# Cross attention with float32r score parts, two heads stacked in TensorE's row halves, and row maxima taken over two banks at a time

**Profiler page.** One profiled execution on the slowest core, in us unless ns is written; L12 is line 12 of the kernel. 1 busy time (PEld: TensorE's weight loads), 2 busy tenths in 40 slices (PEclk: granted clock), 3 DMA queues, 4 the chain that ended last, 5 costly groups with the idle time before them and its releaser, 6 DMA issues. The chain is left out here.

```text
span 3457.3 us, 66202 instructions
## 1 busy us (share of the span) xinstructions
PE 2909.1 (84%) x17320; PEld 1603.3 (46%) x17321; DVE 2269.4 (66%) x7762; ACT 1816.1 (53%) x3180; POOL 311.9 (9%) x133
## 2 busy tenths in 40 slices
PE   6887599898989898989896577768888679999999
PEld 4666233232323232323232455534444368888887
DVE  3555688787868787878785577767777533333333
ACT  5667266665656565656563366745555332222222
POOL 1122000000000000000000477600000000000000
PEclk9999599999989999999998788879999799999999
DMA  6777914333333342423334344443322410000000
GB/s 219 281 264 263 212 41 75 69 72 72 72 72 72 62 81 52 77 63 72 72 72 96 106 151 140 146 116 84 80 81 74 127 37 24 25 24 25 24 29 26
DMA packets 142386, 324.09 MB, mean 94 GB/s; under 512 B 53832, under 2 KB 82040, under 8 KB 136312
## 3 DMA queue, kind: packets, MB, share of 16 engines
q1 hardware_dynamic: 137323, 305.84, 34.3%
q0 software_dynamic: 4752, 14.76, 1.3%
HBM read 200.32 MB, written 112.84 MB: 91 GB/s over the span
## 5 line engine op out<-in xcount | busy, mean ns | idle before, releaser
L861 DVE CUSTOM_DVE_ANT_0 cross_junk<-bank,cross_mask_max 128x400 bf16<-128x400 f32 x2121 | 1095.5, 573 | 257.8 <-issue 136.3
L845 ACT ACTIVATE cross_probs<-bank 128x512 f32<-128x512 f32 (+1 forms) x1664 | 864.7, 602 | 459.5 <-PE bank L785 458.7
L722 PE MATMUL bank<-cross_k_stack,cross_q_stack 96*128 96x401 bf16 (+1 forms) x2122 | 733.6, 350 | 53.6 <-DMA cross_v_aug<-scratch_v 26.5
L785 PE MATMUL bank<-cross_q_stack,cross_k_stack 99*128 99x512 bf16 (+1 forms) x1664 | 648.8, 390 | 98.7 <-issue 98.7
L722 PEld LDWEIGHTS bank<-cross_k_stack,cross_q_stack 96*128 96x128 bf16 x2122 | 207.4, 99 | 666.8 <-DVE cross_mx L861 554.3
L802 PE MATMUL bank<-cross_probs,cross_v_aug 128*17 128x512 f32 (+1 forms) x3328 | 438.8, 599 | 7.5 <-ACT cross_probs L845 7.5
L1830 ACT ACTIVATE expert_h<-bank 128x512 f32<-128x512 f32 x192 | 114.9, 600 | 437.3 <-PE bank L1764 437.2
L785 PEld LDWEIGHTS bank<-cross_q_stack,cross_k_stack 99*128 99x128 bf16 (+1 forms) x1664 | 167.0, 100 | 283.5 <-issue 137.9
L1525 DVE CUSTOM_DVE_ANT_0 self_junk<-bank,causal_q 128x128 bf16<-128x128 f32 (+3 forms) x534 | 245.4, 488 | 67.2 <-PE bank L1399 32.5
L1508 ACT ACTIVATE self_probs<-bank 128x256 f32<-128x256 f32 (+3 forms) x512 | 196.9, 442 | 128.9 <-PE bank L1475 126.6
L1399 PE MATMUL bank<-self_k_stack,self_q_stack 96*128 96x128 bf16 (+3 forms) x534 | 168.0, 324 | 36.8 <-DMA self_vs<-scratch_vs 18.8
(11 more groups left out here) (192 smaller groups left out, 4046.6 us busy)
## 6 DMA issues: line engine op xcount, KB each, us to landing
cross_k_stack<-scratch_k SPq DMA_DIRECT2D x216, 200.1 KB, 7.3
scratch_k<-prep_k_part SPq DMA_DIRECT2D x48, 400.2 KB, 5.1
cross_v_aug<-scratch_v SPq DMA_DIRECT2D x36, 442.0 KB, 11.2
prep_ctx_sb<-ctx_t SPq DMA_DIRECT2D x9, 1601.0 KB, 8.3
prep_mask_b<-mask POOLq DMA_DIRECT2D x9, 1601.0 KB, 7.0
cross_mask_max<-scratch_mask SPq DMA_DIRECT2D x36, 400.2 KB, 3.2
cross_mask_exp<-scratch_mask SPq DMA_DIRECT2D x9, 1601.0 KB, 15.2
scratch_v<-prep_v_aug SPq DMA_DIRECT2D x8, 1768.0 KB, 8.7
```

Source lines behind the costliest of these rows:

```text
L722: mm(bank[:, 0:w], q_stack[0:PARTS, h, tt * P:(tt + 1) * P], k_stack[0:PARTS, h, lo:lo + w], start=True, stop=True).then_inc(m_sems[0], 1)
L785: mm(bank[0:r, :], k_stack[0:ROWS, h, j * P:j * P + r], q_stack[0:ROWS, h, :], start=not masked, stop=True, skip_group_check=masked).then_ ...
L845: act.activation(probs[0:r, step % 2, hh, :], bank[0:r, :], ACT.Exp).then_inc(s_sems[1], 1)
L861: dve.tensor_tensor_reduce(junk[:, (mr.n + mr.before) % 2, 0:w], bank[:, 0:w], mask_max[:, tt, lo:lo + w], 1.0, -FLT_MAX, ALU.add, ALU.max ...
```

**Old kernel.**

| what | value |
|---|---|
| median of 3 runs | 3461.58 us (3454.21 to 3466.86) |
| profiled execution, its span | 3457.3 us |
| 0 to 430 us (preparation) | PE busy 315.90 us, DVE 235.56, ACT 241.81, DMA share 0.76 |
| 520 to 1900 us (cross attention) | 1380 us: PE busy 1226.90 us, DVE 1080.69, ACT 858.20, granted clock 0.95, DMA share 0.37 |
| 2800 to 3457 us (experts) | 657 us: PE busy 620.58 us, DVE 255.45, ACT 166.56 |

**Reference program.**

```python
q = split_heads(layernorm(x) @ W_q.T + b_q)          # (8, 16, 512, 16)
k = split_heads(ctx @ W_k.T + b_k)                   # (8, 16, 1601, 16)
v = split_heads(ctx @ W_v.T + b_v)
scores = einsum('bhqd,bhkd->bhqk', q, k) / sqrt(16)
scores = where(mask, scores, -1e9)
attn = softmax(scores, axis=-1)
out = einsum('bhqk,bhkd->bhqd', attn, v)             # then merged heads @ W_o.T + b_o
x = x + out
x = x + ffn_block(layernorm(x))
```

**Modification.**

- Keys and queries are split into two float32r parts instead of three bf16 parts. A head's stack has 50 rows: three blocks of 16 and two rows for the shift. Two heads are stacked, in partitions 0 to 49 and 64 to 113, so that their score matmuls use different halves of the array's rows.
- The row maxima go by units of two banks: the same 400 keys of two heads. One plain `tensor_reduce` reads both banks. There are 32 units a group instead of 64 chunks, on 2 double banks instead of 3 single ones. The bias of the mask is now added by TensorE, and only where a batch (or the next) is masked.
- TensorE's order: scores and chunks alternate between the halves; the first three scores of a step are issued ahead of the product with v of the step before, across the ends of groups as well. The scores have 3 banks instead of 4.
- ScalarE now copies the output bank and puts all shift rows in place (float32 transposes of two heads at once); VectorE keeps the maxima and the normalisation.
- In the preparation the casts and subtractions for the third parts fall away; the scratch for k and q is float32.

The core of the diff; of the cross attention only the new lines are shown.

```diff
+KP = KEYS + 1
+CHUNKS = ((0, 402), (402, 400), (802, 400), (1202, 400))
 NCH = len(CHUNKS)
+RH, RK, SHIFT = 64, 3 * DK + 2, 32
+HI_AT, LO_AT, LAST_AT = 0, DK, SHIFT + 2
+PAIRS = H // 2
 Q_BLOCKS = ((0, 2, 4), (1, 5), (3,))
...
+        q_stack = sb("q_stack", [P, PAIRS, S], F32R)
         ctx_sb = sb("ctx_sb", [P, 2, KT, KEYS])
-        kf = sb("kf", [P, KT, KEYS])
-        k_part = sb("k_part", [P, KT, 3, KEYS + KEYS % 2], BF16)
+        kf = sb("kf", [P, KT, KP])
+        k_part = sb("k_part", [P, KT, 2, KP], F32R)
         v_aug = sb("v_aug", [P, NG, NKT, HG * VW])
...
-                def key_part(t, part):
-                    if part == 0:
-                        act.wait_ge(s_sems[1], b * S_U + (NCH * (t + 1) + N_S))
-                        act.wait_ge(k_stored[t], b * K_STORE + K_STORE)
-                    else:
-                        act.wait_ge(ksub, b * (2 * KT) + (2 * t + part))
-                    act.activation(k_part[:, t, part, 0:KEYS], kf[:, t, :], ACT.Copy).then_inc(kcast, 1)
+                def keys_high(t):
+                    act.wait_ge(s_sems[1], b * S_U + (NCH * (t + 1) + N_S))
+                    act.wait_ge(k_stored[t], b * K_STORE + K_STORE)
+                    act.activation(k_part[:, t, 0, :], kf[:, t, :], ACT.Copy).then_inc(k_hi_ready, 1)
...
+                def keys_low(t):
+                    dve.wait_ge(k_hi_ready, b * KT + (t + 1))
+                    dve.tensor_tensor(k_part[:, t, 1, :], kf[:, t, :], k_part[:, t, 0, :].bitcast(F32), ALU.subtract)\
+                        .then_inc(k_lo_ready, 1)
...
+UNITS = [(pair, tt, c) for tt in range(TT) for pair in range(2) for c in range(NCH)]
+TURN, NATURAL_STEP, ROWS_STEP = NKT - 3, 3, NKT - 2
+EXTRA_STEPS = (0, 2, 5, 7, 9, NKT - 2)
+def units_begun(j):
+    return (1 if j in EXTRA_STEPS or j == NATURAL_STEP else 0) + 2
+AHEAD = sum(units_begun(j) for j in range(TURN, NKT))
+NATURAL_AT = sum(units_begun(j) for j in range(NATURAL_STEP))
+def first_unit(j):
+    if j >= TURN:
+        return sum(units_begun(i) for i in range(TURN, j))
+    return AHEAD + sum(units_begun(i) for i in range(j)) - (1 if j > NATURAL_STEP else 0)
+assert first_unit(TURN - 1) + units_begun(TURN - 1) == len(UNITS)
...
+    G_M, G_S = len(UNITS) + 1, NKT * HG + 2
     M_U, S_U = NG * G_M, NG * G_S
     PV_STEPS = NG * NKT
+    M_FIRST, S_BEFORE = len(UNITS) + AHEAD, 2
+    S_FIRST = S_BEFORE + HG - 1
...
+        m_units = [psum[:, i * 1024:(i + 1) * 1024].rearrange("p (e n) -> p e n", e=2) for i in range(2)]
+        s_banks = [psum[:, i * 512:(i + 1) * 512] for i in range(4, 7)]
+        pv = psum[:, 7 * 512:8 * 512]
         ident_f, ident_b = consts["identf"], consts["identb"]
+        k_stack = sb("k_stack", [P, PAIRS, KP], F32R)
...
+        def half(hh):
+            return slice((hh % 2) * RH, (hh % 2) * RH + RK)
...
             def load_group(b, g):
                 rows = slice(g * HG * DK, (g + 1) * HG * DK)
+                for part, blocks in ((0, (HI_AT, LO_AT)), (1, (LAST_AT,))):
+                    keys = scr["k"][part, b, rows, :].rearrange("(r e d) n -> e d r n", r=2, e=2)
+                    for e in range(2):
+                        for block_at in blocks:
+                            at = e * RH + block_at
+                            sp.dma_start(k_stack[at:at + DK, 2 * g:2 * g + 2, :].bitcast(F32), keys[e])\
+                                .then_inc(kqv_dma[g], 16)
+                sp.dma_start(q_stack[:, 2 * g:2 * g + 2, :].bitcast(F32).rearrange("p r n -> p (r n)"),
                              scr["q"][b, :, g, :]).then_inc(kqv_dma[g], 16)
                 sp.dma_start(v_aug[:, g].rearrange("p j h c -> p (j h c)"), scr["v"][b, :, g, :])\
                     .then_inc(kqv_dma[g], 16)
...
+            def chunk(unit, at, g, e, masked, full=None):
+                pair, tt, c = UNITS[at]
+                lo, w = CHUNKS[c]
+                out = unit[:, e, 0:w]
+                if masked:
+                    mm(out, ident_b, mask_max[:, tt, lo:lo + w], start=True, stop=False, skip_group_check=True)
+                ins = mm(out, q_stack[half(e), 2 * g + pair, tt * P:(tt + 1) * P],
+                         k_stack[half(e), 2 * g + pair, lo:lo + w], start=not masked, stop=True,
+                         skip_group_check=masked)
+                if full is not None:
+                    ins.then_inc(full, 1)
+            def both(mr, at, g, masked):
+                unit = mr.acquire()
+                chunk(unit, at, g, 1, masked)
+                chunk(unit, at, g, 0, masked, m_sems[0])
+            def score(sr, g, hh, j, masked):
+                r, bank = min(P, KEYS - P * j), sr.acquire()
+                if masked:
+                    for tt in range(TT):
+                        mm(bank[0:r, tt * P:(tt + 1) * P], mask_exp[:, tt, j * P:j * P + r], ident_b,
+                           start=tt == 0, stop=False, skip_group_check=True)
+                mm(bank[0:r, :], k_stack[half(hh), 2 * g + hh // 2, j * P:j * P + r],
+                   q_stack[half(hh), 2 * g + hh // 2, :], start=not masked, stop=True,
+                   skip_group_check=masked).then_inc(s_sems[0], 1)
+            def shift_rows(sr, groups):
                 pe.wait_ge(neg_ready, groups + 1)
+                for pair in range(2):
+                    bank = sr.acquire()
                     for tt in range(TT):
+                        rows = neg_nat[:, tt, 2 * pair:2 * pair + 2, :].bitcast(F32).rearrange("p h c -> p (h c)")
+                        last = tr(bank[:, tt * P:(tt + 1) * P], rows, ident_f)
+                    last.then_inc(s_sems[0], 1)
+            def rows_in_place(sr, n, groups):
+                pe.wait_ge(rows_ready, 2 * (groups + 1))
+                sr.wait_released(n)
...
+            def products(b, g, sr, j):
                 r = min(P, KEYS - P * j)
+                sr.wait_released(sr.n - (HG - 1))
                 if j == 0:
                     pe.wait_ge(pv_copied, b * NG + g + 1)
...
+            def next_scores(sr, mr, g, j, units, at, masked):
+                score(sr, g, 0, j, masked)
+                unit = mr.acquire()
+                chunk(unit, at, units, 1, masked)
+                score(sr, g, 1, j, masked)
+                chunk(unit, at, units, 0, masked, m_sems[0])
+                score(sr, g, 2, j, masked)
+                unit = mr.acquire()
+                chunk(unit, at + 1, units, 1, masked)
+                return unit, at + 1, units
...
+            def heads_of_batch(b, opened, masked):
+                sr = later_ring(pe, s_banks, s_sems, S_U, S_FIRST, b)
+                mr = later_ring(pe, m_units, m_sems, M_U, M_FIRST, b)
                 if masked:
+                    pe.wait_ge(mask_max_dma, 16 * b + 16)
                     pe.wait_ge(mask_exp_dma, 16 * b + 16)
                 for g in range(NG):
+                    for j in range(NKT):
+                        score(sr, g, HG - 1, j, masked)
+                        unit, at, units = opened
+                        chunk(unit, at, units, 0, masked, m_sems[0])
+                        units, at = (g + (2 if j >= TURN else 1)) % NG, first_unit(j)
+                        if j == TURN:
+                            pe.wait_ge(kqv_dma[units], b * KQV + (KQV * (2 if g + 2 >= NG else 1)))
+                            if masked and g == NG - 2:
+                                pe.wait_ge(mask_max_dma, 16 * b + 32)
+                        if j == NATURAL_STEP:
+                            natural(mr, b * NG + g)
+                        elif j in EXTRA_STEPS:
+                            both(mr, at, units, masked)
+                            at += 1
+                        if j == NKT - 1:
+                            rows_in_place(sr, sr.n - 1, b * NG + g + 1)
+                            if masked and g == NG - 1:
+                                pe.wait_ge(mask_exp_dma, 16 * b + 32)
+                        after = (g, j + 1) if j < NKT - 1 else ((g + 1) % NG, 0)
+                        opened = next_scores(sr, mr, *after, units, at, masked)
+                        products(b, g, sr, j)
+                        if j == ROWS_STEP:
+                            shift_rows(sr, b * NG + g + 1)
                 sr.end(), mr.end()
...
             def rows_in(sr, g):
+                for pair in range(2):
+                    bank = sr.take()
+                    for e in range(2):
+                        rows = slice(e * RH + SHIFT, e * RH + SHIFT + 2)
+                        act.activation(q_stack[rows, 2 * g + pair, :], bank[rows, 0:S], ACT.Copy)\
+                            .then_inc((rows_ready, s_sems[1])[e], 1)
+            def outputs(b, g):
+                act.wait_ge(m_sems[0], b * M_U + (M_FIRST + (g - 1) * G_M + NATURAL_AT + 1))
+                act.wait_ge(pv_done, b * PV_STEPS + (g * NKT + 2))
+                act.activation(o_t[:], pv, ACT.Copy).then_inc(pv_copied, 1)
+            rows_in(Ring(act, s_banks, s_sems, S_U, 0), 0)
```

(159 more changed lines are left out.)

279 lines of the change are left out of this document (86 added, 193 removed).

**Effect.** Slower: a run takes 17.5% more time than it did.

The changed kernel takes 4065.16 us (4060.18 to 4074.99), the kernel before 3461.73 us: a ratio of 1.175, with a 95% interval of 1.1732 to 1.1768. The profiled execution spans 4058.2 us.

The account below looks back on a forecast made before the run. VectorE was expected to bound cross attention at 35 us a group, 10 less than before, saving 32 x 10 = 320 us; with some 25 us from the preparation, the forecast was 3110 us, range 3000 to 3230.

Parts of the forecast that it names:

- VectorE sets the pace, some 32 us a group, 35 with friction: Cross attention: 32 units of about 0.95 us, with negation and normalisation 32 us; 35 expected, 10 less than before.
- TensorE needs 27 us a group with the halves side by side, 37 if not: Cross attention: scores and maxima about 11 us if halves run together, 27 with the rest; otherwise about 37 in all.
- The way to the slower side: Cross attention: float32r weight loads of 0.19 us not hidden, 116 matmuls 49 us, with products 62; about 4000 us; slower 0.05.
- The preparation gives 25 us: Preparation: fewer casts and subtractions but more bytes stored; a fifth of TensorE's 114 us wait, some 25 us, gone.
- The rest is untouched: Kernel outside cross attention and the preparation: claimed to be untouched by the change, with no time gained or lost.

**Why the prediction was wrong.**

The kernel went from 3461.7 to 4065.2 us, where 3110 us was forecast. Cross attention, 32 groups of four heads with 13 steps each, grew by 596 us. The main cause is that TensorE ran at 1.2 GHz for most of it (granted clock 0.64, before 0.95), and the forecast had priced all its matmuls from rows at 2.4 GHz. The clock fell because the stacked score matmuls use only 50 rows of the array each. With 14 rows of zeros added to each half, loaded once, and nothing else changed, the clock there was 0.87 and the kernel took 3781.5 us, 284 us less.

The rest of the loss, and the missing gain, is the order within a step. With the products with v moved behind the fourth score alone, the kernel took 3543.8 us, 521 us less, with shorter steps and a clock of 0.88. That clock needs the two halves as well: with the same order but all heads on one half it was 0.59, and the time 4290.9 us. It is argued, not shown, that the order acts on the clock by the pairs it brings together: a score and a chunk that in the changed kernel start apart, at 1415.56 and 1415.99, start together with the products moved, at 1045.59 and 1045.60. The two savings overlap and can't be added; zeros and moved products were not run together.

One group at full clock each (the clock is the eighth value, 1.00), from one negation of the maxima to the next; in this order the kernel before, the changed kernel with rows of zeros, the changed kernel with all heads on one half of 114 rows, and the changed kernel with the products moved; last a group of the changed kernel itself, at 0.53. Columns: stretch, us, then busy us of PE, PEld, DVE, ACT and POOL (x instructions), the granted clock, DMA share and GB/s.

```profile
689.52:730.64 41.12, 40.04 (x241) 13.12 (x240) 35.74 (x138) 28.43 (x55) 0.00 (x0) 1.00 0.43 85
1150.63:1197.58 46.95, 38.47 (x233) 15.49 (x232) 31.39 (x37) 30.62 (x59) 0.00 (x0) 1.00 0.28 51
732.71:782.10 49.39, 44.19 (x233) 22.84 (x232) 31.95 (x38) 31.30 (x58) 0.00 (x0) 1.00 0.27 48
681.62:721.20 39.58, 34.71 (x234) 14.25 (x234) 31.81 (x38) 30.06 (x57) 0.00 (x0) 1.00 0.33 60
1604.54:1669.78 65.24, 60.89 (x233) 23.89 (x232) 32.03 (x38) 31.35 (x59) 0.00 (x0) 0.53 0.27 62
```

Even at full clock the new order is slower than the old, 46.95 against 41.12 us a group. That is some 190 us in 32 groups, so that about 400 of the 596 us are the clock; this is an estimate from single groups.

- *VectorE sets the pace, some 32 us a group, 35 with friction.* This step failed. The sizes held: a unit of 800 took 990 ns (0.95 forecast), VectorE's maxima 30.7 us a group, the exps 28.2. But no engine sets the pace: a step is a chain from the fourth score's exp through the next third score, a chunk that waits for VectorE, the products and the next fourth score. At full clock that chain lasts 2.97 us, or 3.87 in a step with a third unit, against 2.92 before. Summing engines said nothing of it, though the order of issue was there to be read: the fourth score stands behind the products. Even with that mended and at full clock a group took 39.58 us, VectorE busy for 31.81 of them. The forecast also had no term for the turn from batch to batch: TensorE waited there 7 times, 91.3 us in all, before the change, and 90.0 us after it.
- *TensorE needs 27 us a group with the halves side by side, 37 if not.* The overlap is real: in the changed kernel a score and a chunk start at the same 1414.38 us, and such pairs followed each other after 0.23 us (1414.67 and 1414.90), where a score and a chunk took 0.39 us before. The Trainium skill, "TensorEngine Tiling (Array Packing)", section "Theoretical Speedup", gives up to 2x where one dimension is at most 64; the trace agrees for such pairs. The failed step is that all of TensorE's prices were read from rows at 2.4 GHz and carried over: the products alone went from 13.7 to 21.2 us a group, same columns. And the overlap was not worth 10 us: at full clock a group took 46.95 us with it and 49.39 without, and the kernels with halves of 64 rows and with one half of 114 rows took 3781.5 and 3786.0 us.
- *The way to the slower side: weight loads not hidden, 62 us a group, about 4000 us.* Time and pace came out (62.5 us a group) by luck, from another cause. In the full-clock stretches matmuls of the two halves start together. With all heads on one half, scores and chunks of 512 and 400 columns still followed each other every 0.42 and 0.33 us at 1.2 GHz, which is the columns' own time: the loads were hidden there too.
- *The preparation gives 25 us.* It gave 20.2. *The rest is untouched:* its code is, but it took 25.0 us longer.

That fewer rows in use lose the clock, and not merely gaps between matmuls, is shown from three sides. With the score matmuls of all heads on the same 50 rows, TensorE was busy 2378 of 2500 us of cross attention and stayed at 0.52 (4608.7 us). The same instructions on 114 rows went at 0.91 (3786.0 us). And the kernel before, in bf16 and its own order, fell to 0.60 when its score matmuls were cut from 96 and 99 rows to 48 (4154.4 us, from 3461). What exactly the chip counts no run here shows. The Trainium skill, "TensorE: Matmul & The Clock Gate", section "What's actually happening", ties the clock to how busy TensorE has been recently; here the measurement differs, since a stream as busy as that, 2378 of 2500 us, stayed at the lower level. My first theory, that the gaps of the step were the cause, fell with the same run.

**What to carry to other kernels.**

Before stacking less into the array's rows, look at the granted clock of the stage: a saving in rows or in overlapped columns can be paid back by every other matmul there, and unused rows filled with zeros may be worth having. And before counting on heads side by side, see whether the step waits for TensorE's own time: here, at full clock, the overlap gave 2.4 of 49.4 us a group. And where the engines' sums are close, write the step down as a chain of who frees whose bank and find the work that nothing waits for (here the products); it should not stand in front of the work that an idle engine waits for.

**What was not expected of the hardware.**

- At the same pace of 512 columns every 0.76 us with a 400-column chunk between, bf16 matmuls on 96 and 99 rows went from the 1.2 to the 2.4 GHz level (0.76 us from score to score until 1161.09, 0.39 from 1163.83, after a wait that ended at 1156.22), while float32r matmuls on 50 rows stayed at 1.2 GHz (granted clock 0.52 over 2500 us). The type is not the reason: float32r on 114 rows went at 0.91.
- Rows that add nothing to any sum count too: 14 rows of zeros in each half lifted the clock from 0.64 to 0.87.
- Self attention, whose code was not touched, takes 498.0 us from its first score to the experts' first matmul (2857.9 to 3355.9), against 474.5 before (2280.0 to 2754.5), and 498.1 with the rows of zeros too. The kernel before on 48 rows, which also lost the clock in cross attention, took 477.9 (2972.1 to 3450.0), so the extra time goes with the changed kernel and not with that clock. No run here tells why; it is 24 of the 604 us.
